# Layer 0 mixing: two VectorE reciprocals replaced by ScalarE logarithm and exponential with a Newton step on VectorE

### What is the reference?

```python
def step(carry, kv_t):
    aa, bb, pp = carry
    kk, vv = kv_t
    uu_kk = u + kk
    p = jnp.maximum(pp, uu_kk)
    e1 = jnp.exp(pp - p)
    e2 = jnp.exp(uu_kk - p)
    y = (e1 * aa + e2 * vv) / (e1 * bb + e2)
    ww_kk = w + kk
    pu = jnp.maximum(pp + w, ww_kk)
    e1u = jnp.exp(pp + w - pu)
    e2u = jnp.exp(ww_kk - pu)
    aa_n = e1u * aa + e2u * vv
    bb_n = e1u * bb + e2u
    pp_n = pu + jnp.log(bb_n)
    return ((aa_n, bb_n, pp_n), y)
...
x = x + jax.nn.sigmoid(r) * y
h2s = _shift(_ln(x, ln2_g, ln2_b), time_shift)
kk = jnp.square(jax.nn.relu(h2s @ Wck))
x = x + jax.nn.sigmoid(h2s @ Wcr) * (kk @ Wcv)
```

### What does the change do?

ScalarE copies q (513 steps for each of the two channel groups) into a flat tile `q_flat`. From it ScalarE computes the logarithm of a small multiple of q + 1 and of q + bonus, and then the exponential of minus that, which gives rough reciprocals. VectorE refines each by one Newton step, for which it reads q from `q_flat`, and the product with q of the next step reads `q_flat` too. A sign that the Newton step leaves is undone by `neg_bonus`.

```diff
-        ones = room.sb("ones", 1)
+        small_bonus, neg_bonus = room.sb("small_bonus", KD), room.sb("neg_bonus", KD)
+        small, log_small = room.sb("small", 1), room.sb("log_small", 1)
...
+        q_flat = room.sb("q_flat", KD, T + 1)
+        near_inv = room.sb("near_inv", KD, T)
+        near_den = room.sb("near_den", KD, T)
...
         def q_at(i, k, first):
-            return scan[:, first:first + T, B * k + i]
+            return scan[:, first:first + T + 1, B * k + i]
 
...
             def values(i):
-                dve.wait_ge(q_read, ONE + 2 * i + 1)
+                at = CHAIN * i
+                dve.wait_ge(rough_ready, ONE + 2 * i + 1)
+                for k in range(KD):
+                    last = nc.vector.scalar_tensor_tensor(out=near_inv[:, k, :], in0=q_flat[:, k, 0:T], scalar=1.0,
+                                                          in1=inv[:, k, :], op0=ALU.add, op1=ALU.mult)
+                last.then_inc(chain, 1)
+                dve.wait_ge(rough_ready, ONE + 2 * i + 2)
+                for k in range(KD):
+                    last = nc.vector.scalar_tensor_tensor(out=near_den[:, k, :], in0=q_flat[:, k, 0:T],
+                                                          scalar=bonus[:, k:k + 1], in1=den[:, k, :],
+                                                          op0=ALU.add, op1=ALU.mult)
+                last.then_inc(chain, 1)
+                dve.wait_ge(chain, ONE + at + 1)
+                nc.vector.scalar_tensor_tensor(out=near_inv[:], in0=near_inv[:], scalar=-2.0, in1=inv[:],
+                                               op0=ALU.add, op1=ALU.mult).then_inc(chain, 1)
+                dve.wait_ge(chain, ONE + at + 2)
+                nc.vector.scalar_tensor_tensor(out=near_den[:], in0=near_den[:], scalar=-2.0, in1=den[:],
+                                               op0=ALU.add, op1=ALU.mult).then_inc(chain, 1)
+                dve.wait_ge(chain, ONE + at + 3)
+                for k in range(KD):
+                    last = nc.vector.scalar_tensor_tensor(out=near_inv[:, k, :], in0=near_inv[:, k, :], scalar=-1.0,
+                                                          in1=q_flat[:, k, 1:T + 1], op0=ALU.mult, op1=ALU.mult)
+                last.then_inc(chain, 1)
+                dve.wait_ge(chain, ONE + at + 5)
                 dve.wait_ge(v_in, ONE + DMA * (i + 1))
-                nc.vector.reciprocal(inv[:], inv[:]).then_inc(chain, 1)
-                dve.wait_ge(chain, ONE + CHAIN * i + 1)
                 for k in range(KD):
-                    last = nc.vector.tensor_tensor(inv[:, k, :], inv[:, k, :], q_at(i, k, 1), ALU.mult)
-                last.then_inc(chain, 1)
-                dve.wait_ge(q_read, ONE + 2 * i + 2)
-                nc.vector.reciprocal(den[:], den[:]).then_inc(chain, 1)
-                dve.wait_ge(chain, ONE + CHAIN * i + 2)
-                for k in range(KD):
-                    last = nc.vector.tensor_tensor_scan(total[:, k, 1:T + 1], v_sb[:, k, :], inv[:, k, :], 0.0,
+                    last = nc.vector.tensor_tensor_scan(total[:, k, 1:T + 1], v_sb[:, k, :], near_inv[:, k, :], 0.0,
                                                         ALU.add, ALU.mult)
                 last.then_inc(chain, 1)
-                dve.wait_ge(chain, ONE + CHAIN * i + 4)
+                dve.wait_ge(chain, ONE + at + 6)
                 if i:
                     for half in range(2):
                         dve.wait_ge(*side.when_filled("y", i - 1, half))
                 for k in range(KD):
-                    last = nc.vector.scalar_tensor_tensor(out=y[:, k, :], in0=v_sb[:, k, :], scalar=bonus[:, k:k + 1],
-                                                          in1=total[:, k, 0:T], op0=ALU.mult, op1=ALU.add)
+                    last = nc.vector.scalar_tensor_tensor(out=y[:, k, :], in0=v_sb[:, k, :], scalar=neg_bonus[:, k:k + 1],
+                                                          in1=total[:, k, 0:T], op0=ALU.mult, op1=ALU.subtract)
                 last.then_inc(chain, 1)
-                dve.wait_ge(chain, ONE + CHAIN * i + 5)
-                nc.vector.tensor_tensor(y[:], y[:], den[:], ALU.mult).then_inc(chain, 1)
-                dve.wait_ge(chain, ONE + CHAIN * i + 6)
+                dve.wait_ge(chain, ONE + at + 7)
+                nc.vector.tensor_tensor(y[:], y[:], near_den[:], ALU.mult).then_inc(chain, 1)
+                dve.wait_ge(chain, ONE + at + 8)
                 dve.wait_ge(r_in, ONE + DMA * (i + 1))
                 nc.vector.tensor_tensor(y[:], y[:], r_sb[:], ALU.mult).then_inc(y_ready, 1)
 
...
         def _(act):
             act.wait_ge(cols_in, ONE + DMA)
+            act.wait_ge(setup_done, ONE + 4)
             nc.scalar.activation(bonus[:], cols[:, :, 3], ACT.Exp).then_inc(setup_done, 1)
-            act.wait_ge(setup_done, ONE + 4)
+            nc.scalar.activation(small_bonus[:], cols[:, :, 3], ACT.Exp, bias=log_small[:, 0:1]).then_inc(setup_done, 1)
+            act.wait_ge(setup_done, ONE + 7)
 
             def read_q(i):
                 act.wait_ge(y_ready, ONE + i)
-                for out, shift in ((inv, ones[:, 0:1]), (den, None)):
-                    for k in range(KD):
-                        last = nc.scalar.activation(out[:, k, :], q_at(i, k, 0), ACT.Identity,
-                                                    bias=bonus[:, k:k + 1] if shift is None else shift)
-                    last.then_inc(q_read, 1)
+                for k in range(KD):
+                    last = nc.scalar.copy(q_flat[:, k, :], q_at(i, k, 0))
+                last.then_inc(q_read, 1)
+                act.wait_ge(q_read, ONE + i + 1)
+                nc.scalar.activation(inv[:], q_flat[:, :, 0:T], ACT.Ln, scale=SMALL,
+                                     bias=small[:, 0:1]).then_inc(logs_ready, 1)
+                for k in range(KD):
+                    last = nc.scalar.activation(den[:, k, :], q_flat[:, k, 0:T], ACT.Ln, scale=SMALL,
+                                                bias=small_bonus[:, k:k + 1])
+                last.then_inc(logs_ready, 1)
+                for n, out in enumerate((inv, den)):
+                    act.wait_ge(logs_ready, ONE + 2 * i + n + 1)
+                    nc.scalar.activation(out[:], out[:], ACT.Exp, scale=-1.0, bias=log_small[:, 0:1]).then_inc(rough_ready, 1)
 
             def rows_normalised(i):
                 act.wait_ge(shift_ready, ONE + i + 1)
```

More of the change, by code:

```diff
@@ L15 @@
+import math
 from contextlib import ExitStack
@@ L883, in layer0_mix @@
 def layer0_mix(nc, io, keep):
+    SMALL = 1e-8
     FF = 4 * D
@@ L913, in layer0_mix @@
         v_in, r_in, xn_in = room.sem("v_in"), room.sem("r_in"), room.sem("xn_in")
-        q_read, chain, y_ready = room.sem("q_read"), room.sem("chain"), room.sem("y_ready")
+        q_read, logs_ready, rough_ready = room.sem("q_read"), room.sem("logs_ready"), room.sem("rough_ready")
+        chain, y_ready = room.sem("chain"), room.sem("y_ready")
         x1_ready, x1_added = room.sem("x1_ready"), room.sem("x1_added")
@@ L920, in layer0_mix @@
         part_combined, combined = room.sem("part_combined"), room.sem("combined")
-        CHAIN = 6
+        CHAIN = 8
         block = room.block()
@@ L1066, in _ @@
             nc.vector.memset(total[:, :, 0:1], 0.0).then_inc(setup_done, 1)
-            nc.vector.memset(ones[:], 1.0).then_inc(setup_done, 1)
+            nc.vector.memset(small[:], SMALL).then_inc(setup_done, 1)
+            nc.vector.memset(log_small[:], math.log(SMALL)).then_inc(setup_done, 1)
             def values(i):
-                dve.wait_ge(q_read, ONE + 2 * i + 1)
+                at = CHAIN * i
[22 more added lines that the diff above has]
+                dve.wait_ge(chain, ONE + at + 5)
@@ L1141, in combine @@
                     last.then_inc(part_combined if n < TOP0 - 1 else combined, 1)
-            dve.wait_ge(setup_done, ONE + 4)
+            dve.wait_ge(setup_done, ONE + 6)
+            nc.vector.tensor_scalar(neg_bonus[:], bonus[:], -1.0, None, ALU.mult).then_inc(setup_done, 1)
+            dve.wait_ge(setup_done, ONE + 7)
             values(0)
```

### Where does the old version spend its time?

How to read it: one execution, slowest core, us unless ns; L and a number is a source line. 1 busy time by engine, 2 the same in 40 slices (tenths; PEclk the granted TensorE clock), 3 DMA queues, 4 the chain that set the end, 5 groups by cost and what they waited for, 6 DMA issues and landing times. The chain is left out here.

```text
span 3397.7 us, 46461 instructions
## 1 busy us (share of the span) xinstructions
PE 3025.7 (89%) x14629; PEld 1833.1 (54%) x14629; DVE 2115.2 (62%) x6568; ACT 1397.8 (41%) x3126; POOL 1391.7 (41%) x981
## 2 busy tenths in 40 slices
PE   7869995999599997999999999689999668999998
PEld 4447773666355554555555545465666445555554
DVE  4659998996444524566666654522223477888886
ACT  4435664544266661344444433122332333334331
POOL 1437000556154541122222211143005599999992
PEclk9889997999799998999999997799999879999998
DMA  5667543332300001000000000312222200000000
GB/s 180 238 227 233 164 150 106 113 115 80 131 1 1 1 1 44 7 20 1 19 20 19 19 13 13 134 65 83 88 86 89 86 0 7 7 7 7 7 7 13
DMA packets 138188, 221.08 MB, mean 65 GB/s; under 512 B 12896, under 2 KB 106336, under 8 KB 137184
## 3 DMA queue, kind: packets, MB, share of 16 engines
q1 hardware_dynamic: 99136, 146.92, 13.1%
q0 software_dynamic: 18432, 50.36, 4.7%
q10 hardware_dynamic: 20384, 20.84, 1.8%
HBM read 107.45 MB, written 110.62 MB: 64 GB/s over the span
## 5 line engine op out<-in xcount | busy, mean ns | idle before, releaser
L2322 DVE CUSTOM_DVE_ANT_0 a_ps_s<-a_ps_s,a_hide_row,a_fmax 128x384 f32<-128x384 f32 (+3 forms) x512 | 248.7, 554 | 111.5 <-PE a_ps_s L2026 111.5
L3615 POOL TENSOR_TENSOR c_prod<-c_q,c_k 128x2048 f32<-128x2048 f32 x64 | 287.0, 4510 | 36.5 <-DVE c_y L3675 22.4
L3615 POOL TENSOR_TENSOR c_prod<-c_att,c_v 128x2048 f32<-128x2048 f32 x64 | 286.8, 4507 | 17.8 <-DVE c_y L3675 17.8
L2234 POOL TENSOR_SCALAR_AFFINE_SELECT a_probs<-a_probs 128x512 f32<-128x512 f32 x128 | 79.9, 636 | 478.1 <-ACT a_probs L2511 478.1
L1527 POOL TENSOR_TENSOR a_probs<-a_probs,a_causal 128x512 f32<-128x512 f32 (+1 forms) x96 | 157.6, 1651 | 203.1 <-ACT a_probs L1756 203.1
L1756 ACT ACTIVATE a_probs<-a_ps_s 128x512 f32<-128x512 f32 (+1 forms) x384 | 171.1, 536 | 112.1 <-PE a_ps_s L1396 112.1
L3449 PE MATMUL c_side<-c_w_e,c_h2T 128*128 128x512 f32 x448 | 213.2, 634 | 0.8 <-DVEq L3822 0.8
L2511 ACT ACTIVATE a_probs<-a_ps_s 128x512 f32<-128x512 f32 (+1 forms) x384 | 171.6, 534 | 74.4 <-PE a_ps_s L2048 73.5
L709 PE MATMUL p_side<-pe_w_expert,p_sortedT 128*128 x636 | 176.5, 401 | 0.0
L2899 POOL DMA_INDIRECT b_rows<-y_scratch,b_slot_int x64 | 63.2, 987 | 239.4 <-issue 239.4
L3675 DVE TENSOR_REDUCE c_att<-c_prod 128x128 f32<-128x2048 f32 x64 | 143.5, 2278 | 22.6 <-POOL c_prod L3615 22.4
(11 more groups left out here) (508 smaller groups left out, 7267.6 us busy)
## 6 DMA issues: line engine op xcount, KB each, us to landing
p_sorted_in<-sorted_scratch SPq DMA_DIRECT2D x39, 512.0 KB, 5.0
y_scratch<-p_y_out SPq DMA_DIRECT2D x39, 512.0 KB
sorted_scratch<-all_zero ACTq DMA_DIRECT2D x1, 12160.0 KB, 60.4
sorted_scratch<-all_zero SPq DMA_DIRECT2D x1, 9088.0 KB, 30.0
b_sorted_in<-sorted_scratch SPq DMA_DIRECT2D x17, 512.0 KB, 4.6
y_scratch<-b_y_out SPq DMA_DIRECT2D x17, 512.0 KB, 3.2
sorted_scratch<-all_zero ACTq DMA_DIRECT2D x1, 8192.0 KB, 38.0
all_x_res<-x SPq DMA_DIRECT2D x8, 512.0 KB, 5.4
```

The lines of the kernel that those rows point to most:

```text
L2322: last = nc.vector.tensor_tensor_reduce(out=there, in0=there, in1=hide_row[:, (TT - 1 - t) * P:], scale=HD ** -0.5, scalar=fmax[i % 2][:, ...
L3615: nc.gpsimd.tensor_tensor(out, left[:, heads].broadcast_to([P, HALF, HEADS, HD]), right.broadcast_to([P, HALF, HEADS, HD]), ALU.mult).then ...
```

### What were the times without the change?

| | us |
|---|---|
| median of 3 runs | 3397.12 (3395.93 to 3397.33) |
| the profiled execution, own time | 3399.43 |
| its span | 3397.7 |

### What was predicted before the run?

ScalarE's chain through the q block to `down` was taken to bound steady batches. Five batches costing 19 us, less 7 at the start and 2 at the end, gave about 10 us more: 3406 us, range 3397 to 3414.

### Faster or slower?

Run time went up by 0.86%.

The changed kernel took 3424.62 us (median; 3421.87 to 3430.65) against 3396.52 us before (four runs), a ratio of 1.0086 (95% interval 1.0068 to 1.0103): slower by 28 us. The profiled execution took 3430.65 us, so its span lies at the upper end of the runs.

A forecast was written before the change was run, and what follows sets the result against it.

The forecast's parts named there:

- the five steady batches: Batches reading q of a later batch: about 3.9 us more each, 19 us together, from longer q block and slow clock.
- the start: Batch 0: y 4.4 us earlier, ScalarE no longer held up by batch 1's y, `down` after shorter idle; 7 us won.
- the last batches: End of the kernel: the last batches win 1 to 2 us.
- The bound: Steady batch: ScalarE's squares, q block and normalising start `down`; batch goes from 34.7 to 36.9 us, 2.2 us more.
- The term of the table loads: ScalarE's steady q block: one table load of 1.28 us, since the preceding batch's sigmoid needs another table; block 8.2 us.
- The passes themselves: ScalarE's q block: logarithms and exponentials, four times 1024 elements, about 4.6 us.
- The clock: TensorE ahead of `down` in steady batches: about 3 us of idling makes `down` 1.7 us longer.
- The direction: Whole kernel: slower, chance 0.62; within 0.2% 0.32, faster 0.06.
- VectorE's saved time: VectorE in each batch: about 8 us less work, absorbing the 1.69 us wait for GpSimd in steady batches.

### Why was the prediction wrong?

In what follows `up` and `down` are the first and the last of the three matrix products of a batch, the q block is all that ScalarE does on the state q between the two halves of the squares, and the steady batches are the five that read q of a later batch after the start.

**The main cause.** The change is slower by 28 us because ScalarE loads two tables in each q block, one ahead of the logarithms and one ahead of the exponentials, and for the second half of the squares behind the block `down` waits. With the logarithm replaced by an exponential of the same shape, so that one load is left in a steady block and none in the first three, the kernel took 3412.3 us. With both functions replaced by sigmoids, so that no load is left in a block but the first (the one ahead of the sigmoid goes too, but ScalarE idles for over 14 us soon behind it in the changed kernel), it took 3396.8 us, the time of the kernel before (ratio 1.0001, 0.9992 to 1.0011), though every pass that the change adds was still there. The loads are worth the whole net loss; without them the five steady batches still cost 6.0 us more than before, which the start and the last batches win back.

**The bound was named rightly.** The prediction held that `down` of a batch starts when ScalarE has finished the first squares, the q block, the normalising and the second squares, and that only the q block changes. Before, `down` started 20.78 us after `up`, of which 6.05 us were the q block and the wait behind it, so 14.73 us were the rest. With the 9.11 us block, `down` should start 23.84 us after `up`; the trace has 23.82 us (729.15 less 705.33).

**The term of the table loads failed.** The prediction counted one load in a steady block, 8.2 us in all, and its sum for the start names none. The trace shows two of 1.28 us in every block, the first included, and a steady block of 9.1 us. The passes themselves were priced rightly: the block less the copies (2.03 us) and two loads is 4.5 us, and 4.6 us was forecast. The run with one load in a steady block and none in the first three has on this path just the loads that the prediction counted, and its 3412.3 us lie inside the forecast range of 3397 to 3414 us. That the logarithm and the exponential would share a load was assumed; even batch 0, ahead of any sigmoid and right after an exponential in the setup, paid for both.

On such a pair the Trainium skill, page "ScalarE: Activation LUTs", section "Table sets: the hidden batching unit", says that a logarithm and then an exponential need one load, as one set holds both. This trace differs, with eight loads at each of the two lines; the kernel does not choose the tables itself, and the trace does not show which set a load brings. The Trainium skill, same page, section "What ACT_TABLE_LOAD costs", gives 1283 ns for the load, which the trace has, and a drain of about 1380 ns beside it; here taking one load out shortened the block by 1.4 us, so no such drain is seen on the path.

**The start did not win.** The prediction gave it 7 us; it lost 2.8 us. Both loads lie between the copies of batch 0 and its first rough reciprocal, and the load for the setup's exponential now waits for VectorE's setup: it starts at 546.04 us, and at 543.93 us before. So y of batch 0 comes 0.7 us earlier, not 4.4 us. Batch 2's block, with two more loads, then delays the second squares of batch 0, TensorE idles 3.63 us, and `down` takes 15.77 us again, where a short idle and full clock had been forecast. Without loads in the first three blocks, and with all passes kept, the start did win: from the start of `layer0_mix` to `up` of batch 1 that run took 73.2 us, against 78.7 us before and 81.3 us with the loads, and `down` of batch 0 took 14.08 us after 0.93 us of idling.

**The clock was named rightly and sized too low.** The prediction took 1.7 us of slow clock per steady batch. In the changed kernel TensorE was busy for 34.7 to 36.3 us in these batches, against 33.0 us, so 1.7 to 3.3 us. It idles twice there, 1.60 us and 2.91 us; with one load in the block it idled 0.19 us and 2.90 us, and four of the five batches had 34.6 to 34.9 us. Six unneeded matmuls in the second gap brought the clock to 1.00, `down` from 17.0 to 14.08 us, the five batches from 200.55 to 188.82 us, and the kernel to 3411.6 us.

**Sum.** In the two profiled executions the five steady batches cost 27.9 us, not 19; the start cost 2.8 us in place of winning 7; the last batches won 2.5 us, where 1 to 2 us had been forecast. That is 28.1 us. Of the 27.9 us, the fill shows 11.7 us to be slow clock; the rest is mostly the later start of `down`, 3.04 us in a batch. The direction held; the forecast of 3406 us was too low by the uncounted loads, with what they cost in clock.

**VectorE's saved time had no buyer.** The prediction let VectorE's faster work absorb the 1.69 us wait of the steady batch. In the changed kernel that wait vanished behind the longer block, whatever VectorE did. With ScalarE's added work left out, the normalising pass started 14.66 us after `up`, as before (14.65 us): VectorE began 0.85 us earlier, and GpSimd's small operations took 0.84 us longer beside its new passes. The batch took 34.71 us as before, with VectorE busy 25.5 us in place of 34.1 us, and the kernel 3388.8 us (ratio 0.9978). A busy share of 98% did not make VectorE the bound.

### What carries over to other kernels?

Before work moves to another engine, find out whether the place where it lands lies between a wait and its release; an engine that is busy 17 of 35 us had no free time there. Count table loads by each change between functions such as logarithm, exponential and sigmoid in the order in which ScalarE runs them (copies, relu and squares took none here), and do not take it that two functions share a table until a trace shows it. A gap on TensorE costs its own length and can cost slow clock after it, so price both.

### What was not expected of the hardware?

- The logarithm and the exponential took a table load of 1.28 us each, in all eight batches.
- The same idle time ahead of `down`, 2.02 to 2.04 us in the run with no load in the block, was followed by full clock in three of the steady batches (14.08 us) and by a slower `down` in two (15.77 us).
- GpSimd's last small operation ahead of the normalising pass, on 128x4 elements, took 0.20 us beside an idle VectorE or its reciprocal, and, in the run with VectorE's part alone, 0.58 us (in one batch 1.06 us) beside VectorE's passes with two operands. The Trainium skill, page "GPSIMD Engine Reference", section "Specifications", lists contention with VectorE instructions that have two inputs in SBUF; these times agree.
